# A graph network with its dense and its sparse work in one stage after the other, rearranged into two merged stages

**Profiler page.** How to read it: one execution, slowest core, us unless ns; L and a number is a source line. 1 busy time by engine, 2 the same in 40 slices (tenths; PEclk the granted TensorE clock), 3 DMA queues, 4 the chain that set the end, 5 groups by cost and what they waited for, 6 DMA issues and landing times. The chain is left out here.

```text
span 3482.8 us, 49786 instructions
## 1 busy us (share of the span) xinstructions
PE 2995.9 (86%) x12713; PEld 2052.1 (59%) x12713; DVE 2362.2 (68%) x6275; ACT 1700.2 (49%) x3085; POOL 1708.2 (49%) x2225
## 2 busy tenths in 40 slices
PE   8999999999999999999787997979967588666554
PEld 5666666666666666666554886868844354433332
DVE  4778787777777787777644775767868644345666
ACT  4556665666565656666454664646634222111110
POOL 0000000087787877773012655646655365775777
PEclk9999999999999999999898998989989767676555
DMA  2323232222232345444387775867866455443222
GB/s 64 90 84 95 84 95 83 82 74 79 73 85 70 88 134 148 143 137 123 89 290 231 250 254 189 267 212 237 269 205 192 123 173 173 118 143 103 85 84 65
DMA packets 456521, 486.01 MB, mean 140 GB/s; under 512 B 50669, under 2 KB 382000, under 8 KB 456416
## 3 DMA queue, kind: packets, MB, share of 16 engines
q1 hardware_dynamic: 395490, 368.79, 34.5%
q0 software_dynamic: 60928, 116.00, 12.0%
HBM read 214.27 MB, written 270.55 MB: 139 GB/s over the span
## 5 line engine op out<-in xcount | busy, mean ns | idle before, releaser
L984 ACT ACTIVATE h_t<-mm,b_s 128x512 f32<-128x512 f32 x784 | 490.1, 686 | 531.7 <-PE mm L786 525.4
L786 PE MATMUL mm<-h_t,w_s 128*128 128x512 f32 (+2 forms) x1400 | 624.8, 589 | 1.0 <-ACT h_t L984 0.8
L582 POOL DMA_INDIRECT got<-h_tab,idx_now x448 | 447.6, 999 | 140.5 <-issue 132.7
L786 PE MATMUL mm<-high,w_hi 128*128 128x512 f32 (+2 forms) x1120 | 450.7, 402 | 2.5 <-ACT high L984 2.4
L786 PEld LDWEIGHTS mm<-h_t,w_s 128*128 128x128 f32 x1400 | 260.8, 192 | 299.4 <-issue 277.6
L786 PE MATMUL mm<-high,w_lo 128*128 128x512 f32 (+2 forms) x1120 | 433.8, 387 | 0.0
L582 POOL DMA_INDIRECT got<-g_tab,idx_now x336 | 346.2, 1030 | 98.2 <-issue 91.5
L1311 DVE SCALAR_TENSOR_TENSOR g_t<-u_t 128x512 f32<-128x512 f32 x294 | 196.6, 686 | 268.5 <-ACT u_t L992 268.4
L774 PE MATMUL ga<-ident,scaled 112*128 112x112 f32 x1232 | 168.7, 283 | 219.6 <-ACT scaled L1045 101.3
L1345 DVE TENSOR_TENSOR_SCAN h_t<-keep,h_t,ga 128x448 f32<-128x448 f32 (+1 forms) x252 | 276.4, 1134 | 111.9 <-PE ga L774 103.5
L786 PE MATMUL mm<-low,w_hi 128*128 128x512 f32 (+2 forms) x1120 | 343.0, 405 | 8.6 <-DVE low L1305 8.6
(11 more groups left out here) (151 smaller groups left out, 6027.0 us busy)
## 6 DMA issues: line engine op xcount, KB each, us to landing
state_x<-new SPq DMA_DIRECT2D x112, 448.0 KB, 4.8
h_tab<-g_rows_pair SPq DMA_DIRECT2D x112, 448.0 KB, 5.4
state<-state_x SPq DMA_DIRECT2D x112, 448.0 KB, 4.2
g_tab<-g_rows_pair SPq DMA_DIRECT2D x194, 256.0 KB, 2.4
x_t<-in_x_turned SPq DMA_DIRECT2D x97, 256.0 KB, 3.3
g_tab<-y_rows SPq DMA_DIRECT2D x97, 256.0 KB
out_x<-out_rows SPq DMA_DIRECT2D x97, 256.0 KB, 2.3
g_tab<-g_rows_pair SPq DMA_DIRECT2D x84, 224.0 KB, 3.0
```

Source lines behind the costliest of these rows:

```text
L582: pool.indirect_dma_start(out=to, out_offset=None, in_=table, in_offset=bass.IndirectOffsetOnAxis(ap=index, axis=0)).then_inc(done, 16)
L786: last = pe.matmul(to[:, 0:cols], w, m, start=begin and i == 0, stop=end and i == len(weights) - 1)
L984: last = act.activation(to[:, i, 0:c], mm[q][i][:, 0:c], ACT.Tanh, bias=(b2_s if l else b1_s)[:, i:i + 1])
```

**Old kernel.**

| what | value |
|---|---|
| time, median of three runs | 3479.73 us |
| span of the profiled execution | 3482.8 us |
| PE busy | 2995.9 us (86%) |
| DVE busy | 2362.2 us (68%) |
| ACT busy | 1700.2 us (49%) |
| POOL busy | 1708.2 us (49%) |
| DMA | 486.01 MB, mean 140 GB/s |

**Task.**

```python
deg = segment_sum(ones, dst, N)                       # N = 50000 nodes, E = 12500 edges, 128 features
dinv = where(deg > 0, rsqrt(max(deg, 1)), 0)
def cheb(h, W, b):
    agg = segment_sum((h * dinv[:, None])[src], dst, N)
    return concatenate([h, -(agg * dinv[:, None])], -1) @ W + b
h = tanh(cheb(x, W1, b1))                             # 128 -> 256
for _ in range(3): h = tanh(cheb(h, W2, b2))          # 256 -> 256
y = layernorm(x + cheb(h, W3, b3))                    # 256 -> 128
g = y
for i in range(3):                                    # the GIN layers
    msg = relu(g[src] + edge_attr @ Wl[i] + bl[i])
    g = leaky_relu((g + segment_sum(msg, dst, N)) @ W[i] + b[i])
out = layernorm(y + g)
```

**Change tried.** The work is laid out as two lists of pieces, unrolled, which every engine follows in the same order. The first list holds the dense Chebyshev layers in halves (one layer of one block of 512 rows); from the 25th of 49 steps on, half a sparse step of L1 to L5 stands behind nearly every half. The second list holds the dense GIN layers (each block's normed rows are read back and transposed) with half steps of G1 to G3 between them. The dense GIN rows of inner layers are no longer stored: each edge slot carries a chain, the source node's own GIN row, through G1 and G2 in the sparse phases, and stores it beside the slot's result. Sparse blocks hold 512 slots in place of 448 (25 blocks). The scatter of the final slots stands behind everything. The copy of turned-back slot rows goes from VectorE to ScalarE; dense rows are copied out of PSUM by ScalarE and normed in SBUF; there is one set of split sparse operands in place of two. Index tables feed the gathers directly. The split or plain form of each dense layer is as before.

```diff
-ST, SR = 4, 112
+ST, SR = 4, 128
-SPLIT = (L2, L3, L4)
+DENSE_SPLIT = (2, 3)
+def first_stage():
+    halves = [("dense", k, l, h) for k in range(PAIRS) for l in range(5) for h in range(2)]
+    halves.append(("dense_end",))
...
+    sparse = [("sparse", ph, s, part) for ph in range(G1) for s in range(-2, BLOCKS + 2) for part in (0, 1)]
+    first = 10 * PREP_COEFFICIENTS + 1                      # PREP_COEFFICIENTS = 24
+    for i, half in enumerate(halves):
+        plan.append(half)
...
+        upto = len(sparse) * max(0, i + 1 - first) // (len(halves) - first)
+        plan += sparse[done:upto]
+        done = max(done, upto)
+def second_stage():
+    halves = [("gin", k, sub) for k in range(PAIRS) for sub in range(5)] + [("gin_end",)]
+    sparse = [("sparse", ph, s, part) for ph in GIN for s in range(-2, BLOCKS + 2) for part in (0, 1)]
+    for i, half in enumerate(halves):
+        plan.append(half)
+        upto = len(sparse) * (i + 1) // len(halves)
+        plan += sparse[done:upto]
+        done = upto
+    return plan + [("scatter",)]
-        g_tab = [dram(f"g_tab{i}", (N + EP, D)) for i in range(3)]
+        y_tab = dram("y_tab", (N + EP, D))
+        g_tab = [dram(f"g_tab{i}", (2 * EP, D)) for i in range(2)]
+        chain_x = dram("chain_x", (BLOCKS, P, SB))
-        state_hi = [high[q][:, :, 0:SB] for q in range(2)]
-        agg_hi, agg_lo = ([sb(f"{name}{q}", [P, 2, SB], f32r) for q in range(2)]
+        state_hi = sb("state_hi", [P, 2, SB], f32r)
+        agg_hi = sb("agg_hi", [P, 2, SB], f32r)
...
 # TensorE, dense
-                    layer(0)
-                    layer(1)
-                        turn(ga[q], y_rows[q], tiles, rows).then_inc(y_turned, 1)
-                    split_high(2)
-                    gin(0)
-                    split_low(2)
-                    gin(1)
-                    gin_rows(0)
-                    split_high(3)
-                    split_low(3)
-                    gin(2)
-                    gin_rows(1)
-                    layer(4)
+            def dense(k, l, h):
+                if l == 0:
+                    wait(pe, z_ready, 2 * (k - 1) + q + 1)
...
+                    if k:
+                        turn_z(k - 1, h)
+                elif l in DENSE_SPLIT:
+                    pe.wait_ge(h_ready, 8 * k + 2 * (l - 1) + q + 1)
...                                                            # products of high
+                    pe.wait_ge(h_low, low_count(k, l, q))
...                                                            # products of low
 # TensorE, sparse, part 0 then part 1 of step s
+                    if ph in SPLIT:
+                        pe.wait_ge(state_low, m + 1)
+                        pe.wait_ge(agg_low, m + 1)
...                                                            # products of block s - 1
+                    turn_back(...)                             # block s - 2, banks s2 and s0
+                    turn(s1, scaled[q][:, :, 0:D], ST, SR)     # block s
+                    if b >= 2 and ph in HIDDEN:
+                        pe.wait_ge(row_halves, halves_after(n - 2) - 1)
+                    turn(s2 if ph != L5 else s0, scaled[q][:, :, D:2 * D], ST, SR).then_inc(turned, 1)
 # ScalarE, sparse, part 1 of step s
+                        for i, bank in enumerate((s2, s0)):    # block s - 2
+                            act.activation(new_rows[q][:, :, i * D:(i + 1) * D], bank ..., ACT.Copy)
...                                                            # scaled of block s + 1, four activations
+                    act.activation(state_hi[:, :, :], state[q][:, :, :], ACT.Copy).then_inc(state_high, 1)
+                    act.wait_ge(scanned, n + 1)
+                    act.activation(agg_hi[:, :, :], agg[q][:, :, :], ACT.Copy).then_inc(agg_high, 1)
 # VectorE, dense
+                if l == 4:
+                    dve.scalar_tensor_tensor(out=z_t[q][:, 0:c], in0=mm[q][0][:, 0:c], ...).then_inc(z_ready, 1)
+                if (l, h) == (2, 0) and k + 1 < PAIRS:
+                    split_x(k + 1)
+                if (l, h) == (3, 0) and k:
+                    norm_rows(k - 1, z_evac, ln1_done)
 # VectorE, GIN
+                if sub == 1 and k:
+                    norm_rows(k - 1, z2_ready, ln2_done)
 # GpSimd
+            def scatter():
+                for q in range(2):
+                    pool.wait_ge(out_stored[q], 16 * PAIRS)
+                for b in range(BLOCKS):
+                    pool.wait_ge(fin_in[b % 4], 16 * (b // 4 + 1))
+                    for j in range(ST):
+                        put(out, scatter_idx[:, t:t + 1], fin[b % 4][:, j, :], out_scattered[b % 4])
```

More of the change, by code:

```diff
@@ L30 @@
 ZERO_ROW = EP
-CHUNK = 8 * SR
+CHUNK = 800
 CHUNKS = EP // CHUNK
-assert EP % CHUNK == 0
+assert EP % CHUNK == 0 and CHUNK <= ST * H and 4 * COLS <= 512
 INIT_COLS = -(-TAB_ROWS // P)
@@ new lines, in gnn_kernel @@
+        new = [sb(f"new{q}", [P, 2, SB]) for q in range(2)]
+        new_rows = [sb(f"new_rows{q}", [SR, ST, H]) for q in range(2)]
+        s_stats = [sb(f"s_stats{q}", [P, ST, 6]) for q in range(2)]
+        s_mean_var = [sb(f"s_mean_var{q}", [P, ST, 2]) for q in range(2)]
+        s_var = sb("s_var", [P, ST])
+        s_rstd = [sb(f"s_rstd{q}", [P, ST]) for q in range(2)]
+        s_shift = [sb(f"s_shift{q}", [P, ST]) for q in range(2)]
+        s_a = sb("s_a", [P, ST])
+        s_b = sb("s_b", [P, ST])
@@ L250, in gnn_kernel @@
+        fin_out, fin_in = sems("fin_out"), [sem(f"fin_in{i}") for i in range(4)]
+        out_scattered = [sem(f"out_scattered{i}") for i in range(4)]
         block = ctx.enter_context(nc.Block())
         PADS = 4 + 2 + EP // CHUNK + 2
[L256 to L259, removed]
@@ L260, in gnn_kernel, with number, uses @@
-        edge_rows = state[1][:SR, 0, :].rearrange("t (p w) -> t p w", w=4)
+        def number(ph, b):
+            return ph * BLOCKS + b
+        def uses(phases, dmas=1):
+            return [(number(ph, b), dmas) for ph in phases for b in range(BLOCKS)]
+        GOT_AT = tally(uses((L1,), 8) + uses((L2, L3, L4, L5) + GIN, 4))
+        OWN_AT = tally(uses((G1,)))
+        ATTR_AT = tally(uses(GIN))
+        STATE_AT = tally(uses((L2, L3, L4, L5, G2, G3)))
+        RES_AT = tally(uses((L5, G3)))
@@ new lines, in gnn_kernel, with total, after_phase @@
+        STATE_OUT_AT = tally(uses((L1, L2, L3, L4, G1, G2)))
+        RES_OUT_AT = tally(uses((L1, G1)))
+        ROWS_OUT_AT = tally(uses(range(G3)))
+        FIN_OUT_AT = tally(uses((G3,)))
+        CHAIN_OUT_AT = tally(uses((G1,)))
+        CHAIN_LOADED_AT = tally(uses((G2,)))
+        CHAIN_STORED_AT = tally(uses((G1, G2)))
+        STATE_FROM = {L2: L1, L3: L2, L4: L3, L5: L4, G2: G1, G3: G2}
+        def total(at, q):
+            return max(v for n, v in at.items() if n % 2 == q)
+        def after_phase(at, ph, q):
+            return max(v for n, v in at.items() if n % 2 == q and n < number(ph + 1, 0))
@@ L278, in dense_view @@
             return table[N - tiles * rows:N, :].rearrange("(j p) f -> p j f", p=rows)
[L280 to L317, removed]
-            with eng.Fori(peeled, BLOCKS // 2 - 1) as i:
-                body(Step(i, 0))
-                body(Step(i, 1))
-            for s in range(BLOCKS - 2, BLOCKS + 2 + more):
-                body(Step(s // 2, s % 2))
@@ L324, in dma_count @@
-        def dma_count(per_block, phase, half):
-            before = sum(per_block.get(p, 0) for p in range(phase)) * (BLOCKS // 2)
-            return 16 * (before + per_block[phase] * (half + 1))
-        GOT = {p: 4 for p in range(PHASES)} | {L1: 1}
-        ONCE_L1_G1 = {L1: 1, G1: 1}
-        STATE = {L2: 1, L3: 1, L4: 1, L5: 1, G2: 1, G3: 1}
-        STATE_OUT = {L1: 1, L2: 1, L3: 1, L4: 1, G1: 1, G2: 1}
-        RES = {L5: 1, G3: 1}
-        ROWS_OUT = {p: 1 for p in range(G3)}
-        GIN_ONCE = {G1: 1, G2: 1, G3: 1}
@@ new lines, in low_count, with run @@
+        def low_count(k, l, q):
+            return 2 * len(DENSE_SPLIT) * k + 2 * DENSE_SPLIT.index(l) + q + 1
+        def run(dense, dense_end, gin, gin_end, sparse, prep, scatter):
+            for what, *at in first_stage() + second_stage():
+                if what == "dense":
+                    dense(*at)
+                elif what == "dense_end":
+                    dense_end()
+                elif what == "gin":
+                    gin(*at)
+                elif what == "gin_end":
+                    gin_end()
+                elif what == "sparse":
+                    sparse(*at)
+                elif what == "prep":
+                    prep(*at)
+                else:
+                    scatter()
@@ L362, in _, with stage, load_x @@
+        def stage(s, lag):
+            return s - lag if 0 <= s - lag < BLOCKS else None
         @block.sync
         def _(sp):
+            row = lambda a: a.rearrange("(a n) -> a n", a=1)
+            square = lambda a: a.rearrange("(t p) -> t p", p=SR)
+            pad = EP - E
+            def load_x(k):
```

(198 more changed lines are left out.)

1285 lines of the change are left out of this document (559 added, 726 removed).

**Outcome.** The edit cost 29.5% of the run time.

| kernel | median, us | ratio to before, 95% interval |
|---|---|---|
| before | 3481.38 (3478.91 to 3485.25) | |
| changed | 4508.82 (4506.33 to 4510.44) | 1.2953 [1.2935, 1.2971] |

A forecast was written before the change was run, and what follows sets the result against it. The prediction took PE to bound the dense stage, and PE gaps at a falling clock the sparse phases; merged, chains between engines, then VectorE. Its terms, 25 + 680 + 1700 + 1010 + 135, gave 3550 us, range 3260 to 3780.

The forecast's parts named there:

- First 24 steps: Dense steps alone: VectorE's norm of eight tiles, 8 us in one go, holds PE's banks; 28 us a step, 680 us, plus 25 start.
- Steps 25 to 49 with L1 to L5: Merged stretch: 580 us dense and 760 sparse PE work, 4 us lost in each of 75 blocks, phase starts, gathers; 1700 us.
- Second stage: GIN layers with G1 to G3: VectorE becomes the limit, 630 us for 98 blocks and 385 in sparse blocks; 1010 us.
- The scatter: Final scatter by itself at the end: 100 transfers at 0.96 us with 0.3 us between them; 135 us.
- The strongest way to the other side: Merged stretch: ScalarE and VectorE run ahead, PE over 90% busy; stretch 1450 us, kernel 3300; chance of faster 0.40.

**Why the prediction was right in its direction and wrong in its size.**

The forecast was 3550 us in a range of 3260 to 3780; the kernel takes 4508.82 us, 1.2953 times the time of before.

**The main cause.** The new sparse step issues, on PE, the products of the last block, then the turn back, and the transposes of the new block last. In the kernel before the transposes come first, so that the products of the block before them run while VectorE and ScalarE scan and split. In the new order nothing of the sparse work stands there, and one dense piece of 2 to 4 us does not cover a chain of 5 us. With that order alone put into the kernel before, it took 4325 us in place of 3475, and a block of L2 to L4 14.2 us in place of 7.8. The new blocks by themselves, with all sparse work behind the dense, took 16.5 us for 512 slots: 0.032 us a slot, as in that run with its 448. The order is the largest cause that a run shows by itself, not the only one: one set of split operands in place of two, alone in the kernel before, cost 343 us, and the dense layers lost time too (see the account). The code of the change suggests why it was turned: a sparse step has three PSUM banks in place of eight, products are written into two of them and the transposes into two, so that they share one. That three banks force the order is read from the code; it was not tried.

**The account.** Pulled apart, with all sparse work behind the dense, the new pieces take 5358 us against 3479 before. The dense layers alone take 1472 + 924 = 2396 us, where the dense stage had 1727. Of these 669 us, 559 are idle time of PE (177 + 426 us, where it was 44): Chebyshev and GIN layers used to fill each other's gaps, as these figures suggest; no run put them together again. The sparse phases and the scatter take the rest, about 2960 us where they had 1756: 598 us more in L2 to L4, 326 in G1 to G3 with the scatter, 178 in L5, 102 in L1. By the order alone the kernel before lost 538 us in L2 to L4 and 262 in G1 to G3, but only 15 in L5, so that the order can account for most of the loss in the sparse phases, and for none of it in the dense layers. Merging gives back 849 us, and 4509 are left. So the merge works, on pieces that were made 1879 us worse for it.

**First 24 steps, 705 us with the start: 762 us.** The mechanism was right: VectorE norms eight tiles in one go (8 us estimated, 6.9 measured from its first operation to its last), and PE waits 80 us in all for the operation behind the norm that frees its banks. The estimate of 28 us a step should have been 31 on average: about 34 up to 300 us into the kernel and 29.3 from there on.

**Steps 25 to 49 with L1 to L5, 1700 us: 2171 us.** This term failed. It held 1340 us of work on PE (580 dense, 760 sparse) and so left 360 for waits and phase starts; PE was busy for 1600 us and idle for 571. The waits of L2 to L4 were sized rightly: 4 us a block were forecast, and PE waited 259 us for the split and 64 us for ScalarE's copies, 4.3 us a block. Three things were missed.

- PE's own work was counted too low. A dense block was put at 11.7 us, from 16.6 us a block before; over the whole dense stage of the kernel before PE was busy 1683 us for 98 blocks, 17.2 us each, and the dense Chebyshev layers by themselves kept it busy 1295 us, 13.2 us a block at a clock of 0.96.
- The forecast took the full clock. Behind a gap the products start 0.43 us apart in place of 0.23, for as many as 14 of 24 (8.4 us for a block's products in place of 5.7), and the granted clock of L2 to L4 was 0.91. With the halves of a sparse step side by side it was 0.97, and PE's busy time there fell by 49 us.
- L5 took 458 us, 18.3 us a block, and PE was idle for 186 of them: its products wait for rows that ScalarE writes only after VectorE's norm. Without that wait the kernel took 4404.5 us, 104 us less.

**Second stage, 1010 us: 1438 us.** This step failed outright. VectorE was to be the limit by its amount of work, and it was busy 924 of 1438 us, 64%. The amount was estimated fairly well, 9% too high; that it would be continuous was not. Every engine follows one list, and each GIN layer goes from PE over ScalarE and VectorE back to PE: in this stage ScalarE waits 396 us for the products, VectorE 134 us for ScalarE, and PE 237 us for VectorE before the products and 163 before the turn backs, but only 66 us for the sums of the sparse blocks. The GIN layers alone take 924 us with VectorE busy for 567. So most of PE's waiting here stands at the dense GIN pieces and not at the order of the sparse step. Moving VectorE's norm ahead of a wait saved 63 us. Which of the other chains of this stage costs most was not run, and this part of the loss stays open.

**The scatter, 135 us: 135 us.** This term was right.

**The strongest way to the other side**, PE over 90% busy in the merged stretch, did not come about: PE was busy 267 + 1060 + 272 of 2171 us, 74%, at clocks of 0.79 to 0.95. Nearest came the run in which the two halves of each sparse step stand side by side and more dense work lies behind the transposes. Its L2 to L4 reach 84% at a clock of 0.97, and the kernel 4221.3 us, still 1.214 times the time of before.

**What to carry to other kernels.**

Before merging two pipelines, look at each one's own order with the resources that it will have left: if fewer banks or buffers force a block's first operation behind the last block's main work, the pipeline is gone, and the other kernel's pieces must be as long as the whole chain to replace it. Run the new pieces unmerged first; the loss shows there at once (16.5 us for a block of 512 slots, where one of 448 took 7.8). Ask also what the old arrangement overlapped by itself: the dense layers, split into two lists, lost 669 us. A sum of work per engine bounds a merged stage from below only, and each gap on PE has to be priced with the slow products behind it.

**What the runs showed of the hardware that was not expected.**

- In blocks of L2 to L4, gaps of 3.3 to 5 us on PE cost more than their length: the products behind them ran at 1.2 GHz (0.43 us apart) before they returned to 2.4 GHz (0.23). In the kernel before with the new order, L2 to L4 had a mean granted clock of 0.74 in place of 0.94.
- Where PE had gaps anyway, the order lowered the clock further: in the kernel before with the new order, G1 to G3 fell from 0.65 to 0.51 and took 982 us in place of 720, with the same instructions.
